# Odd directions' scan states in PSUM, paired logarithms, and a depthwise accumulator in PSUM

## The chip, the cores and the metric

The kernel runs on one core of a Trainium2 chip. The metric is the device time of one execution in microseconds. An execution has five engines that run side by side, each with its own queue: TensorE (PE; PEld is its weight load), VectorE (DVE), ScalarE (ACT), GpSimd (POOL) and SyncE (SP, which here only issues DMAs). They meet through semaphores. GpSimd works in SBUF alone; the other three compute engines also reach PSUM.

## What is computed

Four layers with residuals, each on a group norm of x, for 2 images of 768 channels of 32 x 32 pixels (L = 1024 positions): a selective scan in four directions (layer 0), attention with quantised operands (layer 1), a depthwise 7 x 7 convolution (layer 2) and attention (layer 3). The change touches layers 0 and 2:

```python
# layer 0, b images, K = 4 directions, DI = 1536 channels, N = 16 states
xs = row-major, column-major, and both flipped          # (b, K, DI, L)
delta = softplus(dts + dt_projs_bias)                   # softplus of a projection
A = -exp(A_logs)
def step(h, inp):
    ut, dt, bt, ct = inp
    dA = exp(dt[..., None] * A)
    h = dA * h + (dt * ut)[..., None] * bt[:, :, None, :]
    y = sum(h * ct[:, :, None, :], axis=-1)
    return (h, y)
y = sum over the four directions, each turned back to row-major
# layer 2
y = conv_general_dilated(x, filt, (1, 1), [(3, 3), (3, 3)], feature_group_count=C)   # 7 x 7 per channel
x = x + y
```

## The kernel before

The stages run one after the other, each in a block of its own: group norm, the scan's inputs, `scan`, `scan_out`, then the attention of layer 1, `depthwise`, the attention of layer 3. Only `scan` and `depthwise` change.

**scan.** A tile is one block of 128 channels of one image; there are 2 x 12 = 24 tiles (`TILES`). A tile has `U` = 64 units i, a unit being one state n = i // 4 in one direction k = i % 4. Directions 1 and 3 (odd i) run down the columns, directions 2 and 3 run backwards. For each unit:

- GpSimd (L703) multiplies a broadcast row of B with `dtu` into slot i % 8 of the ring `g` in SBUF, turned for odd k. At the first four units of a tile it first makes `dtu` (L693) from the deltas.
- ScalarE (L634) takes exp(delta * A) into `dA[i % 2]`, one of two PSUM buffers; it may do so once VectorE has scanned unit i - 2 (semaphore `scanned`).
- VectorE (L714, `recur`) runs the recurrence with `dA` and `g` and writes the states over `g`.
- For odd k the states must be turned back to rows: ScalarE (L596, `turn_back`) copies them, read with a stride, into one of `HC` = 2 buffers `back`. It does this for unit i - 2 at unit i, ahead of unit i's exponential for k = 1 and behind it for k = 3. The semaphore is `turned_back`.
- TensorE (L474, `flipped`, eight transposes) adds the unit from `g` (even) or `back` (odd) into the PSUM tile `states`, one sum for each n, and raises `h_used`.

Behind unit k = 1 VectorE multiplies the finished sum of the state before with C (L720, `times_c`) into `prod`; TensorE adds these products into `ysum` late in the tile (`PRODUCTS_AT`), and ScalarE evacuates `ysum` to `yt` at unit 4 of the next tile (L599). Slot i of `g` is free for unit i + 8: even slots when TensorE has flipped them (`h_used`), odd slots when they have been turned back.

The softplus for the next tile's four directions is spread over the units by hand, each step behind the exponential of its unit on ScalarE: `take_raw` (`RAW_AT`, L580 and L581: absolute value and relu of the projection in `ysum`, read turned for odd k, after TensorE's `steps` at `STEPS_AT`), `decay` (`DECAY_AT`, an exponential), `plus` (`PLUS_AT`), `log` (`LOG_AT`, L590), `take_delta` (`DELTA_AT`, L593). TensorE sums the parts in `ysum` in five steps from `ADD_AT`; its last step waits for the logarithm (`logged`). Logarithm and exponential are in different tables of ScalarE, so each logarithm has a table load ahead of it and the next exponential another one.

**depthwise.** A tile is one block of 128 channels of one image, 12 in all. The 49 taps are shared: 21 on VectorE, 11 on GpSimd, 17 on TensorE. VectorE runs its taps one after the other over the accumulator `acc` in SBUF (L1850 the first, L1854 the other 20, each waiting for the one before), then adds GpSimd's sum `rest` (L1862) and TensorE's sum `ps` (L1865) into the residual `xr`. ScalarE scales one window of the padded input for each of GpSimd's taps into a ring of three `term` buffers (L1790), GpSimd adds them into `rest` (L1816), TensorE multiplies windows with diagonal matrices (L1830) which ScalarE makes once for each block of channels (L1770). ScalarE fills the pad for the tile after next's buffer (L1764) once VectorE's last add of the tile before is done (`added`). VectorE copies the next block's taps to `cur` (L1839) behind its third tap of an image 0.

Of the kernel before, what the change touches and what calls it, by code (L numbers as in the profile page):

```python
# [316 lines left out]
def scan(nc, sems, ident_in, w_dt, params, xc_dram, xdbl_dram, y_dram):  # L317
# [10 lines left out]

    U = NK * NS
# [9 lines left out]
    LOG_AT = (22, 30, 38, 46)  # L339
# [12 lines left out]
    def turned(ap):  # L352
        return ap.rearrange("p (a b) -> p b a", a=H)

    def plain(ap):
        return ap.rearrange("p (a b) -> p a b", a=H)
# [4 lines left out]
    with ExitStack() as ctx:  # L361
# [102 lines left out]
        def _(pe):  # L464
# [40 lines left out]
            pe.wait_ge(cleared, 6)  # L505
# [18 lines left out]
            with pe.Fori(0, TILES // 2) as pair:  # L524
                for s in range(2):
                    t = pair * 2 + s
                    for i in range(U):
# [4 lines left out]
                        if k % 2:  # L532
                            pe.wait_ge(turned_back, t * (U // 2) + (i // 2 + 1 + RING // 2))
                            unit = back[:, i // 2 % HC]
                        else:
                            pe.wait_ge(scanned, t * U + (i + 1 + 2))
                            unit = g[:, i % RING]
# [33 lines left out]
        def _(act):  # L571
# [23 lines left out]
            def turn_back(o, i):  # L595
                act.activation(plain(back[:, o % HC]), turned(g[:, i % RING]), ACT.Identity).then_inc(turned_back, 1)  # L596
# [24 lines left out]
            with act.Fori(0, TILES // 2) as pair:  # L621
                for s in range(2):
                    t = pair * 2 + s
                    for i in range(U):
# [4 lines left out]
                        act.wait_ge(scanned, t * U + (i + 1))  # L629
                        if k == 1:  # L630

                            act.wait_ge(h_used, t * U + (i - 2 - 2 * HC + 1 + USED))
                            turn_back((i - 2) // 2, i - 2)
                        act.activation(dA[i % 2][:], delta[:, s, k], ACT.Exp,  # L634
                                       scale=a_par[:, s, k * NS + n:k * NS + n + 1]).then_inc(exp_ready, 1)
                        if k == 3:
                            act.wait_ge(h_used, t * U + (i - 2 - 2 * HC + 1 + USED))
                            turn_back((i - 2) // 2, i - 2)
# [29 lines left out]
            act.wait_ge(scanned, U * TILES + 2)  # L668
# [7 lines left out]
        def _(pool):  # L676

            pool.memset(g[:, RING - 1], 0.0).then_inc(cleared, 1)
            pool.sem_inc(g_ready, 1)
            with pool.Fori(0, NB) as b:  # L680
                with pool.Fori(0, JT // 2) as pair:
                    for s in range(2):
                        t = b * JT + pair * 2 + s
                        for i in range(U):
# [13 lines left out]
                            if k % 2:  # L698
                                pool.wait_ge(turned_back, t * (U // 2) + (i // 2 + 1))
# [7 lines left out]
        def _(v):  # L707
            def recur(i, k, u):
# [5 lines left out]
                v.tensor_tensor_scan(y, x, y, 0.0, ALU.mult, ALU.add).then_inc(scanned, 1)  # L714
# [19 lines left out]
            v.sem_inc(scanned, 2)  # L734
            v.wait_ge(const_loaded, 16)
            v.tensor_scalar(minus[:], ident[:], -1.0, None, ALU.mult).then_inc(cleared, 1)
            v.wait_ge(cleared, 5)
# [5 lines left out]
            v.wait_ge(cleared, 6)  # L743
# [977 lines left out]
def depthwise(nc, sems, xn, xr, filt, ident_in):  # L1721
# [11 lines left out]
    with ExitStack() as ctx:  # L1733
# [4 lines left out]
        acc = a.sb("acc", [P, L])  # L1738
# [3 lines left out]
        ps = [a.ps(f"ps{b}", [P, L]) for b in range(NB)]  # L1742
        i_loaded, filled, padded, cur_ready, diag_ready, multiplied, pooled, summed, tapped, added = (
# [280 lines left out]
```

## Time and profile before

| | before |
|---|---|
| median of 3 runs | 8485.96 us (8483.08 to 8486.02) |
| the profiled execution | 8485.1 us, span 8483.3 us |
| scan stage, first to last evacuation | 698.4 to 5136.0 us |
| depthwise stage | 6700 to 7326 us |
| busy share of the span | PE 79%, DVE 70%, ACT 62%, POOL 52% |

The span is the profiled time from the first to the last instruction; 1.8 us lie around it. An instruction's row gives its length or mean length, and the idle time of its engine just before it with the event that ended it. Neighbouring instructions of an engine overlap a little, so lengths add up to slightly more than the time between starts.

### The profile page before, as it was taken

What the parts mean: (1) busy time and instruction counts of PE and PEld (TensorE: products, weight loads), DVE (VectorE), ACT (ScalarE), POOL (GpSimd) and SP (SyncE); (2) the same over time, 40 slices, a digit from 0 to 9 for tenths busy, and PEclk for the clock granted to TensorE, in tenths of its full rate; (3) what the DMA queues carried; (4) which work ended last, traced back from release to release, by engine and by line L of the source; (5) the groups of instructions that cost most, each with busy time, mean ns of one, the idle gap of its engine ahead of it and who ended that gap; (6) DMA issues with size and microseconds to landing.
All of it is one profiled execution on the core that took longest, in us unless ns stands there. A gap on an engine that the chain in (4) does not pass through costs nothing. (4 is left out here: it accounts for less than half of the span.)

```text
span 8483.3 us, 82342 instructions
## 1 busy us (share of the span) xinstructions
PE 6659.6 (79%) x27762; PEld 3999.5 (47%) x27762; DVE 5924.8 (70%) x4670; ACT 5233.6 (62%) x4759; POOL 4377.1 (52%) x1819
## 2 busy tenths in 40 slices
PE   8987777777777777777777777999788866499999
PEld 3434555555555555555555553444344322245554
DVE  5436888888888888888888884311797599602552
ACT  1127889998888999888889983101686133102551
POOL 0007888888888888888888882100000266300000
PEclk9988888888889888988888888999899887799999
DMA  2111111111111111111111113012211000022112
GB/s 80 69 66 45 50 55 57 55 53 52 57 50 55 58 54 54 54 55 53 56 54 55 55 50 142 34 36 37 42 31 54 4 0 0 18 75 67 45 45 71
DMA packets 192730, 432.94 MB, mean 51 GB/s; under 512 B 70635, under 2 KB 75243, under 8 KB 192188
## 3 DMA queue, kind: packets, MB, share of 16 engines
q1 hardware_dynamic: 192396, 428.64, 15.5%
q8 instruction: 190, 3.11, 0.1%
q14 instruction: 144, 1.18, 0.0%
HBM read 341.15 MB, written 87.43 MB: 51 GB/s over the span
## 5 line engine op out<-in xcount | busy, mean ns | idle before, releaser
L703 POOL TENSOR_TENSOR scan_g<-scan_b_row,scan_dtu 128x1024 f32<-128x1024 f32 x1536 | 3612.5, 2380 | 575.4 <-PE scan_states L474 494.6
L714 DVE TENSOR_TENSOR_SCAN scan_g<-scan_dA,scan_g 128x1024 f32<-128x1024 f32 x1536 | 3463.5, 2280 | 636.6 <-ACT scan_dA L634 619.2
L634 ACT ACTIVATE scan_dA<-scan_delta,scan_a_par 128x1024 f32<-128x1024 f32 x1536 | 1681.7, 1112 | 165.3 <-DVE scan_g L714 164.0
L596 ACT ACTIVATE scan_back<-scan_g 128x1024 f32<-128x1024 f32 x769 | 1543.7, 2007 | 149.8 <-DVE scan_g L714 148.1
L474 PE MATMUL scan_states<-scan_ident,scan_back 128*128 128x128 f32 x6144 | 999.3, 315 | 581.4 <-ACT scan_back L596 580.9
L474 PE MATMUL scan_states<-scan_ident,scan_g 128*128 128x128 f32 x6144 | 965.4, 309 | 577.5 <-DVE scan_prod L720 577.2
L474 PEld LDWEIGHTS scan_states<-scan_ident,scan_back 128*128 128x128 f32 x6144 | 823.5, 163 | 892.4 <-ACT scan_back L596 803.2
L474 PEld LDWEIGHTS scan_states<-scan_ident,scan_g 128*128 128x128 f32 x6144 | 820.7, 161 | 824.3 <-issue 824.3
L1503 DVE TENSOR_REDUCE att_top<-att_ps_s 128x1 f32<-128x1024 f32 x320 | 390.8, 1221 | 245.6 <-PE att_ps_s L1404 211.9
L1854 DVE SCALAR_TENSOR_TENSOR dw_acc<-dw_pad,dw_cur,dw_acc 128x1024 f32<-128x1024 f32 x240 | 556.2, 2318 | 8.4
L1830 PE MATMUL dw_ps<-dw_pad,dw_diag 128*128 128x512 f32 x816 | 382.7, 631 | 185.3 <-ACT dw_diag L1770 104.8
L1488 POOL MEMSET att_turned<- 128x8192 bf16 (+1 forms) x2 | 13.9, 6926 | 985.1 <-POOLq L1169 521.6
L1816 POOL TENSOR_TENSOR dw_rest<-dw_rest,dw_term 128x1024 f32<-128x1024 f32 x120 | 383.7, 3198 | 160.0 <-ACT dw_term L1790 151.8
L720 DVE TENSOR_TENSOR scan_prod<-scan_states,scan_ct 128x1024 f32<-128x1024 f32 x360 | 434.0, 1205 | 10.7 <-PE scan_states L474 4.6
L1413 PE MATMUL att_ps_t<-att_ident,att_prob 128*128 128x128 f32 x2576 | 352.9, 281 | 83.3 <-DVE att_prob L1521 77.3
L474 PE MATMUL scan_ysum<-scan_ident,scan_prod 128*128 128x128 f32 x3080 | 413.8, 288 | 1.4 <-DVE scan_prod L720 1.4
L1413 PEld LDWEIGHTS att_ps_t<-att_ident,att_prob 128*128 128x128 f32 x2576 | 289.8, 143 | 253.2 <-DVE att_prob L1521 177.4
L1812 POOL TENSOR_TENSOR dw_rest<-dw_term 128x1024 f32<-128x1024 f32 x12 | 39.8, 3316 | 709.3 <-ACT dw_term L1790 709.3
L1404 PE MATMUL att_ps_s<-att_k,att_q 96*128 96x512 f32 (+1 forms) x902 | 364.9, 510 | 41.2 <-DMA att_k<-qk 28.0
L1457 ACT ACTIVATE att_prob<-att_ps_s,att_top,att_scale 128x1024 f32<-128x1024 f32 x320 | 384.0, 1200 | 8.0 <-DVE att_top L1505 7.7
L474 PEld LDWEIGHTS scan_ysum<-scan_ident,scan_prod 128*128 128x128 f32 x3080 | 377.8, 150 | 1.6 <-DVE scan_prod L720 1.6
L1425 PE MATMUL att_ps_o<-att_turned,att_val 128*96 128x512 f32 (+1 forms) x944 | 363.1, 506 | 2.4 <-ACT att_turned L1466 1.3
(196 smaller groups left out, 8279.0 us busy)
## 6 DMA issues: line engine op xcount, KB each, us to landing
scan_b_row<-xdbl_dram SPq DMA_DIRECT2D x384, 512.0 KB, 3.6
scan_xc<-xc_dram SPq DMA_DIRECT2D x25, 512.0 KB, 3.1
y_dram<-scan_yt SPq DMA_DIRECT2D x25, 512.0 KB, 5.4
z_dram<-pin_zt SPq DMA_DIRECT2D x24, 512.0 KB, 2.7
xc_dram<-pin_xc SPq DMA_DIRECT2D x24, 512.0 KB, 4.0
out_y<-y_dram SPq DMA_DIRECT2D x4, 3072.0 KB, 11.1
out_z<-z_dram SPq DMA_DIRECT2D x4, 3072.0 KB, 12.3
proj_o<-o SPq DMA_DIRECT2D x8, 1536.0 KB, 6.7
```

What stands on the lines that cost most here:

```text
L474: mm = pe.matmul(out[:, m * P:(m + 1) * P], data[:, m * P:(m + 1) * P], ident[:], start=first and m % (BLOCKS // NH) == 0, stop=last, is_t ...
L596: act.activation(plain(back[:, o % HC]), turned(g[:, i % RING]), ACT.Identity).then_inc(turned_back, 1)
L634: act.activation(dA[i % 2][:], delta[:, s, k], ACT.Exp, scale=a_par[:, s, k * NS + n:k * NS + n + 1]).then_inc(exp_ready, 1)
L703: pool.tensor_tensor(turned(unit) if k % 2 else plain(unit), plain(b_row[:, n % 2]), plain(dtu[:, k]), ALU.mult).then_inc(g_ready, 1)
L714: v.tensor_tensor_scan(y, x, y, 0.0, ALU.mult, ALU.add).then_inc(scanned, 1)
L720: v.tensor_tensor(blocks(prod[:, n % PR]), blocks(states[:]), c.unsqueeze(2).to_broadcast([P, BLOCKS, P]), ALU.mult).then_inc(c_done, 1)
L1413: mm = pe.transpose(ps_t[:, t], prob[:, (i + 1) % 2, t * P:(t + 1) * P], ident[:])
L1457: act.activation(prob[:, nb % 2], ps_s[nb % 2][:], ACT.Exp, scale=scale[:, s:s + 1], bias=top[:, nb % 2, 1:2], accum_out=den[:, nb % 2, 0: ...
L1503: v.reduce_max(top[:, nb % 2, 0:1], ps_s[nb % 2][:], AX.X).then_inc(found, 1)
L1816: pool.tensor_tensor(rest[:, b], rest[:, b], term[:, i % RING], ALU.add).then_inc(pooled, 1)
L1830: mm = pe.matmul(half, diag[:, s, i], window(b, ON_DVE + ON_POOL + i)[:, h * H // 2:(h + 1) * H // 2], start=i == 0, stop=i == ON_PE - 1)
L1854: v.scalar_tensor_tensor(out=rows(acc[:]), in0=window(b, i), scalar=cur[:, s, i:i + 1], in1=rows(acc[:]), op0=ALU.mult, op1=ALU.add).then_ ...
```

## The change

1. In `scan`, `recur` writes an odd unit's states over its exponentials in `dA[1]` (PSUM) and no longer over `g`. `turn_back` reads them there. The exponential of the next odd unit goes to the same buffer, so `turn_back` now stands ahead of the exponential for both odd directions, and the exponential waits for `turned_back`. GpSimd's odd slots of `g` are free once scanned. The starting counts of `scanned` and `cleared` are shifted to fit, and a memset of one slot on GpSimd goes away.
2. `LOG_AT` goes from (22, 30, 38, 46) to (22, 22, 38, 38): the logarithms of two directions run one behind the other.
3. In `depthwise`, `acc` moves from SBUF to PSUM.

```diff
--- before.py
+++ after.py
@@ -336,7 +337,7 @@
     RAW_AT = (6, 10, 14, 18)
     DECAY_AT = (8, 16, 24, 28)
     PLUS_AT = (12, 20, 26, 34)
-    LOG_AT = (22, 30, 38, 46)
+    LOG_AT = (22, 22, 38, 38)
     DELTA_AT = (26, 34, 42, 50)
     ADD_AT = (18, 26, 34, 42)
     SKIP_AT = 50
@@ -502,7 +503,7 @@
             pe.sem_inc(p_done, ADDED)
             pe.sem_inc(skipped, 1)
             pe.wait_ge(const_loaded, 16)
-            pe.wait_ge(cleared, 6)
+            pe.wait_ge(cleared, 5)
             pe.wait_ge(c_loaded, 16 * NB)
             for b in range(NB):
                 for m in range(BLOCKS):
@@ -533,7 +534,7 @@
                             pe.wait_ge(turned_back, t * (U // 2) + (i // 2 + 1 + RING // 2))
                             unit = back[:, i // 2 % HC]
                         else:
-                            pe.wait_ge(scanned, t * U + (i + 1 + 2))
+                            pe.wait_ge(scanned, t * U + (i + 1 + RING))
                             unit = g[:, i % RING]
                         flipped(states, unit, k == 0, k == NK - 1).then_inc(h_used, 1)
                         if i == 0:
@@ -593,7 +594,7 @@
                 act.activation(delta[:, s, k], ysum[:], ACT.Identity).then_inc(delta_ready, 1)
 
             def turn_back(o, i):
-                act.activation(plain(back[:, o % HC]), turned(g[:, i % RING]), ACT.Identity).then_inc(turned_back, 1)
+                act.activation(plain(back[:, o % HC]), turned(dA[i % 2][:]), ACT.Identity).then_inc(turned_back, 1)
 
             def evacuate():
                 act.activation(yt[:], ysum[:], ACT.Identity).then_inc(y_evac, 1)
@@ -626,16 +627,14 @@
                         if i == 0:
                             act.wait_ge(a_made, t * 2 + 2)
                             act.wait_ge(delta_ready, t * NK + NK)
-                        act.wait_ge(scanned, t * U + (i + 1))
-                        if k == 1:
+                        act.wait_ge(scanned, t * U + (i - 1 + RING))
+                        if k % 2:
 
                             act.wait_ge(h_used, t * U + (i - 2 - 2 * HC + 1 + USED))
                             turn_back((i - 2) // 2, i - 2)
+                            act.wait_ge(turned_back, t * (U // 2) + (i // 2 + RING // 2))
                         act.activation(dA[i % 2][:], delta[:, s, k], ACT.Exp,
                                        scale=a_par[:, s, k * NS + n:k * NS + n + 1]).then_inc(exp_ready, 1)
-                        if k == 3:
-                            act.wait_ge(h_used, t * U + (i - 2 - 2 * HC + 1 + USED))
-                            turn_back((i - 2) // 2, i - 2)
                         if i == EVACUATE_AT:
                             act.wait_ge(p_done, t * NS + (ADDED + 1))
                             act.wait_ge(y_stored, t * 16 + 16)
@@ -665,7 +664,7 @@
                         if i == A_AT:
                             act.wait_ge(a_loaded[1 - s], pair * 16 + (16 * (s + 1)))
                             make_a(1 - s, t * 2 + 2)
-            act.wait_ge(scanned, U * TILES + 2)
+            act.wait_ge(scanned, U * TILES + RING)
             act.wait_ge(h_used, U * TILES - 1 - 2 * HC + 1 + USED)
             turn_back(U // 2 - 1, U - 1)
             act.wait_ge(p_done, NS * TILES + (ADDED + 1))
@@ -674,8 +673,6 @@
 
         @block.gpsimd
         def _(pool):
-
-            pool.memset(g[:, RING - 1], 0.0).then_inc(cleared, 1)
             pool.sem_inc(g_ready, 1)
             with pool.Fori(0, NB) as b:
                 with pool.Fori(0, JT // 2) as pair:
@@ -696,7 +693,7 @@
                             if k == 0:
                                 pool.wait_ge(b_loaded[n % 2], t * (8 * NS) + (16 * (n // 2 + 1)))
                             if k % 2:
-                                pool.wait_ge(turned_back, t * (U // 2) + (i // 2 + 1))
+                                pool.wait_ge(scanned, t * U + (i + 1))
                             else:
                                 pool.wait_ge(h_used, t * U + (i + 1 + USED - RING))
                             unit = g[:, i % RING]
@@ -711,7 +708,7 @@
                 x, y = dA[i % 2][:], g[:, i % RING]
                 if k >= 2:
                     x, y = dA[i % 2][:, L - 1::-1], g[:, i % RING, L - 1::-1]
-                v.tensor_tensor_scan(y, x, y, 0.0, ALU.mult, ALU.add).then_inc(scanned, 1)
+                v.tensor_tensor_scan(x if k % 2 else y, x, y, 0.0, ALU.mult, ALU.add).then_inc(scanned, 1)
 
             def times_c(n, c, h_count, p_count):
 
@@ -731,16 +728,16 @@
             v.memset(c_last[:], 0.0).then_inc(d_ready, 1)
             v.memset(ones[:], 1.0).then_inc(cleared, 1)
             v.memset(pick[:], 0.0).then_inc(cleared, 1)
-            v.sem_inc(scanned, 2)
+            v.sem_inc(scanned, RING)
             v.wait_ge(const_loaded, 16)
             v.tensor_scalar(minus[:], ident[:], -1.0, None, ALU.mult).then_inc(cleared, 1)
-            v.wait_ge(cleared, 5)
+            v.wait_ge(cleared, 4)
             v.memset(pick[0:1, :], 1.0).then_inc(cleared, 1)
             v.wait_ge(c_turned, 1)
             for b in range(NB):
                 v.tensor_copy(ct[:, b].rearrange("p n m -> p m n"), blocks(dA[b][:])[:, :, 0:NS]).then_inc(c_ready, 1)
             v.wait_ge(c_ready, NB)
-            v.wait_ge(cleared, 6)
+            v.wait_ge(cleared, 5)
             for b in range(NB):
                 with v.Fori(0, JT // 2) as pair:
                     for s in range(2):
@@ -1735,11 +1732,11 @@
         ident = a.sb("ident", [P, P])
         diag = a.sb("diag", [P, 2, ON_PE, P])
         pad = a.sb("pad", [P, NB, H + 2 * MARGIN, PW])
-        acc = a.sb("acc", [P, L])
         rest = a.sb("rest", [P, NB, L])
         term = a.sb("term", [P, RING, L])
         cur = a.sb("cur", [P, 2, TAPS])
         ps = [a.ps(f"ps{b}", [P, L]) for b in range(NB)]
+        acc = a.ps("acc", [P, L])
         i_loaded, filled, padded, cur_ready, diag_ready, multiplied, pooled, summed, tapped, added = (
             sems(f"dw_{n}") for n in ("i_loaded", "filled", "padded", "cur_ready", "diag_ready", "multiplied",
                                       "pooled", "summed", "tapped", "added"))
```

## Rows read from the trace of the kernel before

**Rows 1.** Window of the scan: length, busy us (and instructions) PE, PEld, DVE, ACT, POOL.

```profile
900.00:1100.00 200.00, 145.07 (x778) 106.05 (x776) 174.07 (x90) 178.99 (x143) 176.25 (x75) 0.89 0.17 56
```

**Rows 2.** Evacuations of ysum: ns min/median/max, first and last start us.

```profile
L599 ACT ACTIVATE scan_yt<-scan_ysum x25: 1004/1026/1035, 698.4 to 5136.0; 128x1024 f32<-128x1024 f32 x25
```

**Rows 3.** Groups by line: count, busy us, mean ns, idle before and its releasers.

```profile
L703 POOL TENSOR_TENSOR scan_g<-scan_b_row,scan_dtu 128x1024 f32<-128x1024 f32 x1536 | 3612.5, 2380 | 575.4 <-PE scan_states L474 494.6 <-ACT scan_back L596 60.8 <-POOL scan_dtu L693 17.3
L714 DVE TENSOR_TENSOR_SCAN scan_g<-scan_dA,scan_g 128x1024 f32<-128x1024 f32 x1536 | 3463.5, 2280 | 636.6 <-ACT scan_dA L634 619.2 <-POOL scan_g L703 2.2
...
L596 ACT ACTIVATE scan_back<-scan_g 128x1024 f32<-128x1024 f32 x769 | 1543.7, 2007 | 149.8 <-DVE scan_g L714 148.1 <-PE scan_states L474 0.8
...
L693 POOL TENSOR_TENSOR scan_dtu<-scan_delta,scan_xc 128x1024 f32<-128x1024 f32 x96 | 254.2, 2648 | 85.3 <-ACT scan_delta L593 80.7 <-POOL scan_g L703 4.7
```

**Rows 4.** Timeline of the scan: start us, length us, engine, line, operation; [idle before].

```profile
1998.84 28.00 POOL L703 TENSOR_TENSOR scan_g<-scan_b_row,scan_dtu 128x1024 f32<-128x1024 f32 x12
...
2010.48 2.29 DVE L714 TENSOR_TENSOR_SCAN scan_g<-scan_dA,scan_g 128x1024 f32<-128x1024 f32 x1 [1.59 <-ACT scan_dA L634]
...
2013.80 4.46 DVE L714 TENSOR_TENSOR_SCAN scan_g<-scan_dA,scan_g 128x1024 f32<-128x1024 f32 x2
...
2063.03 6.64 DVE L714 TENSOR_TENSOR_SCAN scan_g<-scan_dA,scan_g 128x1024 f32<-128x1024 f32 x3
...
2067.60 2.00 ACT L596 ACTIVATE scan_back<-scan_g 128x1024 f32<-128x1024 f32 x1 [0.16 <-DVE scan_g L714]
...
2070.72 2.29 DVE L714 TENSOR_TENSOR_SCAN scan_g<-scan_dA,scan_g 128x1024 f32<-128x1024 f32 x1 [1.05 <-ACT scan_dA L634]
```

**Rows 5.** Depthwise stage: by tile as in rows 2, then timeline as in rows 4.

```profile
L1854 DVE SCALAR_TENSOR_TENSOR dw_acc<-dw_pad,dw_cur,dw_acc x240: 1271/3244/3272, 6709.1 to 7322.0; 128x1024 f32<-128x1024 f32 x120
L1816 POOL TENSOR_TENSOR dw_rest<-dw_rest,dw_term x120: 2982/3209/3382, 6714.0 to 7290.6; 128x1024 f32<-128x1024 f32 x120
L1862 DVE TENSOR_TENSOR xr<-dw_rest,dw_acc x12: 1224/1226/3245, 6763.5 to 7323.3; 128x1024 f32 x8, 128x1024 f32<-128x1024 f32 x4
L1865 DVE TENSOR_TENSOR xr<-xr,dw_ps x12: 1220/1220/1221, 6764.7 to 7324.5; 128x1024 f32 x8, 128x1024 f32<-128x1024 f32 x4
...
6708.35 62.05 PE L1830 MATMUL dw_ps<-dw_pad,dw_diag 128*128 128x512 f32 x136 [13.51 <-ACT dw_pad L1764]
...
6711.65 2.33 DVE L1839 COPY dw_cur<-filters 128x49 f32 x1
...
6768.16 5.06 ACT L1770 ACTIVATE dw_diag<-dw_ident,dw_cur 128x128 f32<-128x128 f32 x17
6768.41 3.06 POOL L1816 TENSOR_TENSOR dw_rest<-dw_rest,dw_term 128x1024 f32<-128x1024 f32 x1 [11.55 <-ACT dw_term L1790]
...
7296.88 26.38 DVE L1854 SCALAR_TENSOR_TENSOR dw_acc<-dw_pad,dw_cur,dw_acc 128x1024 f32<-128x1024 f32 x20
```

**Rows 6.** take_raw's first activation, 100 calls, as in rows 2.

```profile
L580 ACT ACTIVATE scan_t_u<-scan_ysum,scan_bd x100: 1114/1115/1117, 604.2 to 4996.8; 128x1024 f32<-128x1024 f32 x100
```

**Rows 7.** Timeline: flips and take_raw, then a log slot and a handover.

```profile
2005.52 1.97 PE L474 MATMUL scan_states<-scan_ident,scan_back 128*128 128x128 f32 x8 [1.95 <-ACT scan_back L596]
...
2009.41 1.20 PE L474 MATMUL scan_states<-scan_ident,scan_back 128*128 128x128 f32 x8 [0.21 <-ACT scan_back L596]
...
2012.37 1.11 ACT L580 ACTIVATE scan_t_u<-scan_ysum,scan_bd 128x1024 f32<-128x1024 f32 x1 [0.97 <-PE scan_ysum L467]
...
2047.98 1.28 ACT L590 ACT_TABLE_LOAD   x1
...
2054.58 1.11 ACT L634 ACTIVATE scan_dA<-scan_delta,scan_a_par 128x1024 f32<-128x1024 f32 x1
...
2055.82 2.29 DVE L714 TENSOR_TENSOR_SCAN scan_g<-scan_dA,scan_g 128x1024 f32<-128x1024 f32 x1 [0.73 <-ACT scan_dA L634]
```

**Rows 8.** Timeline of the scan stage's prologue, ScalarE.

```profile
644.19 1.05 ACT L587 ACTIVATE scan_t_w<-scan_t_u 128x1024 f32<-128x1024 f32 x1
...
645.27 1.06 ACT L590 ACTIVATE scan_t_l<-scan_t_w 128x1024 f32<-128x1024 f32 x1
```

## Prediction before the run

> **What bounds the kernel now.** Two stages change, scan and depthwise; the rest keeps its instructions and its time. I read the busy time by stage first [rows 1]: in 200 us of the scan VectorE is busy 174.1, ScalarE 179.0, GpSimd 176.3, so no engine is full and the waits decide. The scan's 24 tiles have a period of (5136.0 - 698.4)/24 = 184.9 us, from the first and last of 25 evacuations of ysum [rows 2]. The costliest groups [rows 3] show VectorE's scan idle for 636.6 us, 619.2 of it on ScalarE's exponentials; GpSimd's idle (575.4) is mostly the ring of g being full, which costs nothing.
>
> The timeline shows why [rows 4]. Call four units k0 to k3 a group; 16 make a tile. Bare work of VectorE: scan to next scan (6.64 - 2.28)/2 = 2.18, and from scan k1 over the product to scan k2 3.32 (2010.48 to 2013.80), so 3 x 2.18 + 3.32 = 9.86 a group, 157.8 a tile. Of the other 27.1 us a tile 636.6/24 = 26.5 are the waits of rows 3; 0.6 are left for small operations at unit 40. The longest sits before k1: of three scans from 2063.03 the second, k3, ends at 2063.03 + 2.18 + 2.28 = 2067.49. ScalarE starts the turned copy 0.11 later, copies for 2.00, takes the exponential 1.11, and scan k1 starts at 2070.72, 3.23 after k3's end, where 2.08 would be no wait. That makes a group 2.28 + 3.23 + 3.32 + 2.18 = 11.01 and a tile 176.8 with those 0.6; ScalarE's other work (24 activations and 8 table loads a tile) costs the remaining 8.1.
>
> In the depthwise stage [rows 5] a tap on VectorE takes 1.27 or 3.24 us, median 3.24. In the last tile, begun when GpSimd's adds (last start 7290.6) are over, 20 taps run in 26.38 (1.32 each). GpSimd's add is 3.21, against 2.38 for the same operation in the scan, where VectorE reads one operand from PSUM and one from SBUF [rows 3]. The two slow each other when VectorE's both inputs lie in SBUF. A tile (12 in all: a block of 128 channels of one image) takes (7324.5 - 6764.7)/11 = 50.9.
>
> **The scan, part by part.** The scan of odd units writes over its exponentials, so the turned copy reads PSUM. Its new price is not in the trace as such; the nearest row is take_raw's read of ysum, turned for odd directions and plain for even: 100 calls lie between 1.114 and 1.117 [rows 6]. So turning costs nothing out of PSUM. Plain, without that row's bias, the evacuation takes 1.026 [rows 2]; I take 1.03, between 1.00 and 1.12. The upper bound, the 2.00 of today, is a rival below.
>
> The exponential of the next odd unit now must wait for that copy's end on its own engine: in the prologue an activation that needs the one before it starts 0.03 after its end (645.24, 645.27) [rows 8]. Queued behind this wait is all of ScalarE; VectorE waits for it. New chain from k3's start: 2.28 + 0.11 + 1.03 + 0.03 + 1.11 + 0.13 = 4.69 to k1 (0.13 lies between an exponential's end and its scan, 2055.69 to 2055.82 [rows 7]), then 3.32 + 2.18: 10.19 a group, 163.0 + 0.6 = 163.6 a tile. VectorE still waits 0.3 at k1.
>
> For k3 the copy is moved ahead of its exponential: 2.41 after the last k3's end scan k1 starts, at 4.69 it ends, copy and exponential need 2.41, and k3 is due at 2.41 + 3.32 + 2.18 = 7.91, so 0.8 us is free. What ScalarE does in slot k2 beyond that slack delays k3:
> - Raw slots (units 6, 10, 14, 18). take_raw waits for TensorE's flip of k3 and the projection behind it. The copy ends 1.14 after k3; where TensorE had idled 0.21, its flip of a copy took 1.20 and take_raw began 3.0 after the copy (2009.41 to 2012.37); after 1.95 idle a flip took 1.97, so 3.75 [rows 7]. take_raw starts at 4.15 to 4.9, needs 2.12, then 2.30 for copy and exponential: k3 starts 0.65 to 1.4 late. TensorE will have idled about 2 us, so I take 1.2, near the second row; x 4 = 4.8.
> - Log slots (22, 38). Two logarithms share a pair of table loads: exponential done at 3.40, load 1.28 [rows 7], logs 1.06 + 1.0 [rows 8], copy 1.0, load 1.28, exponential 1.11, handover 0.13: k3 starts at 10.25, 2.35 late; x 2 = 4.7. Two pairs of loads fewer are 5.1 us less of ScalarE per tile, already in this sum. The second logarithm of each pair now runs 8 units earlier; its input is written at units 20 and 34 and TensorE reads it at 30 and 46 as before, so nobody waits for the move.
> - Slots k0 (decay, plus, evacuate) hold one activation of 1.05 in the 1.1 us between exponential and k3's end; slots 26, 34, 42, 50 fit: nothing. Their cover is k0's scan; without it each costs up to 1.05.
>
> Tile: 163.6 + 9.5 = 173.1, so 11.8 x 24 = 283 us saved. Bounds: no extras 163.6 (511 saved); extras and one more us a group lost, 189.1 (101 lost).
>
> Next in line is GpSimd: 12 units in 28.00, 2.33 each [rows 4], plus 4 products of 2.65 [rows 3] and their waits: 149.3 + 10.6 + 0.7 = 160.6 a tile, under 173.1. Its odd slots now come free with the scan and no longer with the copy: earlier. TensorE: odd flips come earlier, and the copy's wait for a back slot (the flip four units ago) now also holds k3's exponential; it cost 0.8 us in the whole run [rows 3], so nothing. SP's loads keep their places and gates. The removed GpSimd memset lies in its wait for the first deltas (80.7 in all four [rows 3]): nothing.
>
> The scan itself writes PSUM over its own input. No row shows VectorE reading and writing one PSUM tile. Nearest rows: 2.28 for PSUM and SBUF into SBUF [rows 3], and 1.22 for an add with either source [rows 5]. I take 2.28 and no change; the other end, one more pass, is the slower rival.
>
> **The depthwise stage.** With acc in PSUM each tap has one SBUF input, the form that ran beside GpSimd without loss in the scan. Value 1.32 (uncontended row), ends 1.27 and 3.24. Per tile: the first tap at most the 1.22 of other full-rate operations; 20 x 1.32 = 26.4; two adds of 1.22; in 5 tiles the copy of taps, 2.33 beside GpSimd (both in SBUF, so it stays): 30.1, or 32.4; in all 7 x 30.1 + 5 x 32.4 = 373. TensorE, hidden so far, is level: 136 matmuls, two tiles, in 62.05 [rows 5], 31.0 a tile, 372 in all. It needs a pad filled and diagonals made during the tile before; in the second tile the diagonals ended at 6773.22, 7.3 us after the first tile's last add (6764.7 + 1.22): on time. GpSimd, after that add, restarts 2.5 later (6768.41) with 8 adds left, 18.8 at 2.35, and loses up to 5.1 to the diagonals in every second tile: done by 26.4, while the taps end at 27.6. On time, by 1.2 us. From 6708.3 about 376 for the coupling, so the end moves from 7325.8 to 7084: 241 saved, say 240.
>
> The add with its source in PSUM, 1.220, and the one from SBUF, 1.224 to 1.226, cost the same here [rows 5]. The Trainium skill, VectorE: DVE Perf Modes, section "The TRN2 errata", gives VectorE a larger fixed cost from PSUM than from SBUF (120 against 58 cycles at 0.96 GHz); an estimate from that page is 0.065 us a tap, 1.3 a tile, 16 us less saved and 7978 in the end.
>
> **Sum.** The profiled execution took 8485.1 around a span of 8483.3; the median shown is 8485.96, so 0.9 more, nothing here. 8485.1 - 283 - 240 = 7962.
>
> **Rivals.**
> - Depthwise gains nothing: a tap that reads and writes one PSUM tile at full rate goes at half rate, 2.3, and the tile stays near 50. For: no row has it. Against: nothing either; the matmuls that accumulate in PSUM are another engine. 8485 - 283 = 8202; chance 0.12.
> - Slower: the scan over its own exponentials pays another pass, 1.06 (2.28 [rows 3] less a 1.22 add [rows 5]). A group is 10.19 + 2 x 1.06 = 12.31, the extras hide, a tile 197.6: 12.7 x 24 = 305 lost and, the same cause holding, no depthwise gain: 8790. It decides from 283/768 = 0.37 us per odd scan. Against: the scan spends two passes' time per element, so reads and writes can alternate. 0.08.
> - The turned read costs 2.00 out of PSUM too: chain 3.38, group 11.16, tile 179.2 + 9.5; 8485 + 91 - 240 = 8336. Rows 6 speak against; 0.04. The Trainium skill, PSUM — Partial Sum Buffer, section "Specifications (TRN2)", warns that non-contiguous patterns in PSUM slow matmuls; ScalarE's turned reads of ysum show no such cost here.
> - ScalarE's extras hide fully: 8485 - 511 - 240 = 7734; 0.06.
> - The extras cost twice as much: tile 182.6, 8485 - 55 - 240 = 8190; 0.06.
> - The forecast, 0.64; its own range 7850 (half the extras hidden, tile 168.4, 396 saved) to 8100 (tile 178.8).
>
> The range 7850 to 8230 takes in the forecast's own, the first rival and the doubled extras. About 0.2% (17 us) is what a measurement tells from no change. Faster: all but the second rival, 0.92, less 0.02 for cases that cancel; slower 0.08.
>
> **What would show it.** Turned copy near 1.03; scan idle before k1 near 0.3; period of evacuations near 173; half the table loads at the logarithm; taps at 1.3 and GpSimd's add at 2.35 side by side; TensorE's blocks in the stage without gaps. Scans of two lengths, or taps of 2.3, would show the forecast wrong.

## The result and the profile after

The changed kernel takes 7975.97 us in the median (7967.97 to 7984.66), a ratio of 0.94 [0.9383, 0.9416] to the kernel before. The forecast was 7962. Its profiled execution took 7976.4 us around a span of 7974.6, so 508.7 us less than the 8485.1 from which the sum was made: about 263 in the scan and 247 in the depthwise stage.

**Scan.** The window, the evacuations and the costliest groups of the changed kernel, to be read beside [rows 1 to 3] (L700 was L703, L711 was L714, L597 was L596, L717 is the product, L720 before; L636 is the exponential, L581 and L582 are `take_raw`, L591 the logarithm):

```profile
900.00:1100.00 200.00, 154.70 (x840) 115.12 (x839) 185.90 (x95) 159.07 (x152) 186.47 (x80) 0.90 0.18 60
```

```profile
L600 ACT ACTIVATE scan_yt<-scan_ysum x25: 1003/1026/1032, 698.2 to 4872.7; 128x1024 f32<-128x1024 f32 x25
```

```profile
L700 POOL TENSOR_TENSOR scan_g<-scan_b_row,scan_dtu 128x1024 f32<-128x1024 f32 x1536 | 3590.8, 2379 | 338.6 <-PE scan_states L475 325.3
L711 DVE TENSOR_TENSOR_SCAN scan_dA<-scan_dA,scan_g 128x1024 f32<-128x1024 f32 x768 | 1758.3, 2289 | 206.4 <-ACT scan_dA L636 203.6
L711 DVE TENSOR_TENSOR_SCAN scan_g<-scan_dA,scan_g 128x1024 f32<-128x1024 f32 x768 | 1743.4, 2270 | 96.7 <-ACT scan_dA L636 96.7
...
L597 ACT ACTIVATE scan_back<-scan_dA 128x1024 f32<-128x1024 f32 x769 | 786.4, 1023 | 517.3 <-DVE scan_dA L711 514.7
...
L717 DVE TENSOR_TENSOR scan_prod<-scan_states,scan_ct 128x1024 f32<-128x1024 f32 x360 | 435.4, 1209 | 50.3 <-PE scan_states L475 45.0
```

The turned copy fell from 2.007 to 1.023 us. The scan in place in PSUM costs 2.289 against 2.270 for the form that writes SBUF. VectorE's scans idle 206.4 + 96.7 = 303.1 us where they idled 636.6. The period of a tile is (4872.7 - 698.2)/24 = 173.9 us, against 184.9 before: 263 us saved in 24. One wait of VectorE has grown: its products wait 50.3 us instead of 10.7, of which 45.0 for TensorE.

The timeline of VectorE and ScalarE shows a plain group and what still breaks it. First come the small operations at unit 40, with GpSimd at work beside them: a copy of C's last column, a sum, and the 128 x 128 diagonal of D with which TensorE adds D times the input. Then come two plain groups:

```profile
1843.61 4.69 POOL L700 TENSOR_TENSOR scan_g<-scan_b_row,scan_dtu 128x1024 f32<-128x1024 f32 x2 [0.49 <-PE scan_states L475]
...
1845.78 0.23 DVE L759 COPY scan_c_last<-scan_ct 128x8 f32<-128x8 f32 x1
1845.92 0.14 DVE L760 TENSOR_REDUCE scan_d_sum<-scan_bd 128x1 f32<-128x4 f32 x1
1846.10 2.28 DVE L762 TENSOR_SCALAR scan_d_diag<-scan_ident,scan_d_sum 128x128 f32<-128x128 f32 x1
1848.30 2.29 DVE L711 TENSOR_TENSOR_SCAN scan_dA<-scan_dA,scan_g 128x1024 f32<-128x1024 f32 x1
...
1856.11 1.02 ACT L597 ACTIVATE scan_back<-scan_dA 128x1024 f32<-128x1024 f32 x1 [1.07 <-DVE scan_dA L711]
1857.17 2.24 ACT L636 ACTIVATE scan_dA<-scan_delta,scan_a_par 128x1024 f32<-128x1024 f32 x2
1858.41 2.30 DVE L711 TENSOR_TENSOR_SCAN scan_dA<-scan_dA,scan_g 128x1024 f32<-128x1024 f32 x1 [0.16 <-ACT scan_dA L636]
...
1868.54 2.30 DVE L711 TENSOR_TENSOR_SCAN scan_dA<-scan_dA,scan_g 128x1024 f32<-128x1024 f32 x1 [0.16 <-ACT scan_dA L636]
```

From k1 to k1 a plain group takes 1868.54 - 1858.41 = 10.13. The diagonal takes 2.28 us and ends (1848.38) as GpSimd's second product does (1848.30). It takes as long in all 24 tiles, against 0.286 in the kernel before:

```profile
L765 DVE TENSOR_SCALAR scan_d_diag<-scan_ident,scan_d_sum x24: 285/286/289, 808.2 to 5064.7; 128x128 f32<-128x128 f32 x24
```

```profile
L762 DVE TENSOR_SCALAR scan_d_diag<-scan_ident,scan_d_sum x24: 2275/2283/2289, 800.4 to 4805.2; 128x128 f32<-128x128 f32 x24
```

Next, the product at a tile's end, a raw slot and a log slot:

```profile
1893.17 1.22 DVE L717 TENSOR_TENSOR scan_prod<-scan_states,scan_ct 128x1024 f32<-128x1024 f32 x1 [1.85 <-PE scan_states L475]
...
1945.72 1.12 ACT L581 ACTIVATE scan_t_u<-scan_ysum,scan_bd 128x1024 f32<-128x1024 f32 x1 [2.32 <-PE scan_ysum L468]
1946.73 1.11 ACT L582 ACTIVATE scan_delta<-scan_ysum,scan_bd 128x1024 f32<-128x1024 f32 x1
1947.73 1.02 ACT L597 ACTIVATE scan_back<-scan_dA 128x1024 f32<-128x1024 f32 x1
1948.79 2.16 ACT L636 ACTIVATE scan_dA<-scan_delta,scan_a_par 128x1024 f32<-128x1024 f32 x2
1949.94 2.30 DVE L711 TENSOR_TENSOR_SCAN scan_dA<-scan_dA,scan_g 128x1024 f32<-128x1024 f32 x1 [1.93 <-ACT scan_dA L636]
...
1966.06 1.28 ACT L591 ACT_TABLE_LOAD   x1
1967.35 2.01 ACT L591 ACTIVATE scan_t_l<-scan_t_w 128x1024 f32<-128x1024 f32 x2
1969.26 1.01 ACT L597 ACTIVATE scan_back<-scan_dA 128x1024 f32<-128x1024 f32 x1
1970.29 1.28 ACT L636 ACT_TABLE_LOAD   x1
1971.59 2.16 ACT L636 ACTIVATE scan_dA<-scan_delta,scan_a_par 128x1024 f32<-128x1024 f32 x2
1972.74 2.30 DVE L711 TENSOR_TENSOR_SCAN scan_dA<-scan_dA,scan_g 128x1024 f32<-128x1024 f32 x1 [2.09 <-ACT scan_dA L636]
```

In this tile the raw slot of unit 14 loses 1.93, as `take_raw` waits 2.32 for TensorE's projection; the other three leave 0.24 idle, and their groups are 0.35 longer than a plain one. Such a long wait at unit 14 comes in 4 of the 24 tiles; in the mean the four raw slots lose 2.2 us a tile. A group with a log slot takes 12.32, so 2.19 more than a plain one. From k1 to k1, in the mean of all tiles, a tile adds up to 16 x 10.13 = 162.1, raw slots 2.2, log slots 4.4, small operations at unit 40 2.3, the product's wait at unit 57 2.0, and 1.2 in the groups that hold the evacuation, a `take_delta` at unit 34 or 50, or the tile's end: 174.2, where the evacuations give 173.9.

**Depthwise.** The tile's rows, to be read beside [rows 5] (L1851 was L1854, L1813 was L1816, L1859 and L1862 were L1862 and L1865), and TensorE's group, whose last numbers are the idle time before it:

```profile
L1851 DVE SCALAR_TENSOR_TENSOR dw_acc<-dw_pad,dw_cur,dw_acc x240: 1274/1290/1291, 6446.9 to 6812.7; 128x1024 f32<-128x1024 f32 x120
L1847 DVE TENSOR_SCALAR dw_acc<-dw_pad,dw_cur x12: 1280/1280/1287, 6445.6 to 6786.2; 128x1024 f32<-128x1024 f32 x12
L1859 DVE TENSOR_TENSOR xr<-dw_rest,dw_acc x12: 1220/1220/1223, 6474.9 to 6814.0; 128x1024 f32 x8, 128x1024 f32<-128x1024 f32 x4
...
L1813 POOL TENSOR_TENSOR dw_rest<-dw_rest,dw_term x120: 2352/2364/2382, 6450.4 to 6802.4; 128x1024 f32<-128x1024 f32 x120
```

```profile
L1827 PE MATMUL dw_ps<-dw_pad,dw_diag 128*128 128x512 f32 x816 | 359.1, 602 | 13.5 <-ACT dw_pad L1761 13.5
```

Taps and GpSimd's adds run side by side at 1.29 and 2.36, where their medians were 3.24 and 3.21. TensorE's only idle time in its 816 matmuls is the 13.5 ahead of the first: one block of 359.1 us. The first tap, which only writes the accumulator, takes 1.280 into PSUM where it took 0.746 into SBUF, 6.4 us in 12 tiles. A tile takes (6814.0 - 6474.9)/11 = 30.8 us instead of 50.9. From the first tap to the end of the last add (6815.2 + 1.2) the stage takes 370.8 us, against 617 before.

### The profile page after: what moved, and what is told of

Read it like the earlier page. It is cut to its first block and busy times, and to the rows that moved or that the text cites. A ratio compares the mean times of both kernels' runs of the same rounds, so it can differ in the third digit from the quotient of the medians.

```text
span 7974.6 us, 82976 instructions
## 1 busy us (share of the span) xinstructions
PE 6539.4 (82%) x27725; PEld 3974.6 (50%) x27762; DVE 5707.2 (72%) x4670; ACT 4472.4 (56%) x4663; POOL 4241.2 (53%) x1818
## 5 line engine op out<-in xcount | busy, mean ns | idle before, releaser
L700 POOL TENSOR_TENSOR scan_g<-scan_b_row,scan_dtu 128x1024 f32<-128x1024 f32 x1536 | 3590.8, 2379 | 338.6 <-PE scan_states L475 325.3
L711 DVE TENSOR_TENSOR_SCAN scan_dA<-scan_dA,scan_g 128x1024 f32<-128x1024 f32 x768 | 1758.3, 2289 | 206.4 <-ACT scan_dA L636 203.6
L636 ACT ACTIVATE scan_dA<-scan_delta,scan_a_par 128x1024 f32<-128x1024 f32 x1536 | 1702.8, 1117 | 310.4 <-DVE scan_g L711 286.3
L711 DVE TENSOR_TENSOR_SCAN scan_g<-scan_dA,scan_g 128x1024 f32<-128x1024 f32 x768 | 1743.4, 2270 | 96.7 <-ACT scan_dA L636 96.7
L475 PE MATMUL scan_states<-scan_ident,scan_back 128*128 128x128 f32 x6144 | 947.8, 305 | 168.4 <-ACT scan_back L597 164.8
L597 ACT ACTIVATE scan_back<-scan_dA 128x1024 f32<-128x1024 f32 x769 | 786.4, 1023 | 517.3 <-DVE scan_dA L711 514.7
L690 POOL TENSOR_TENSOR scan_dtu<-scan_delta,scan_xc 128x1024 f32<-128x1024 f32 x96 | 252.5, 2630 | 675.3 <-ACT scan_delta L594 670.6
L717 DVE TENSOR_TENSOR scan_prod<-scan_states,scan_ct 128x1024 f32<-128x1024 f32 x360 | 435.4, 1209 | 50.3 <-PE scan_states L475 45.0
L475 PE MATMUL scan_ysum<-scan_ident,scan_prod 128*128 128x128 f32 x3080 | 434.5, 297 | 1.4 <-DVE scan_prod L717 1.4
L475 PEld LDWEIGHTS scan_ysum<-scan_ident,scan_prod 128*128 128x128 f32 x3080 | 394.8, 154 | 1.6 <-DVE scan_prod L717 1.6
L1827 PE MATMUL dw_ps<-dw_pad,dw_diag 128*128 128x512 f32 x816 | 359.1, 602 | 13.5 <-ACT dw_pad L1761 13.5
```

Source lines behind the costliest of these rows:

```text
L475: mm = pe.matmul(out[:, m * P:(m + 1) * P], data[:, m * P:(m + 1) * P], ident[:], start=first and m % (BLOCKS // NH) == 0, stop=last, is_t ...
L597: act.activation(plain(back[:, o % HC]), turned(dA[i % 2][:]), ACT.Identity).then_inc(turned_back, 1)
L636: act.activation(dA[i % 2][:], delta[:, s, k], ACT.Exp, scale=a_par[:, s, k * NS + n:k * NS + n + 1]).then_inc(exp_ready, 1)
L700: pool.tensor_tensor(turned(unit) if k % 2 else plain(unit), plain(b_row[:, n % 2]), plain(dtu[:, k]), ALU.mult).then_inc(g_ready, 1)
L711: v.tensor_tensor_scan(x if k % 2 else y, x, y, 0.0, ALU.mult, ALU.add).then_inc(scanned, 1)
L717: v.tensor_tensor(blocks(prod[:, n % PR]), blocks(states[:]), c.unsqueeze(2).to_broadcast([P, BLOCKS, P]), ALU.mult).then_inc(c_done, 1)
```

## Experiments

Each run is timed beside the kernel before on its chip, whose median lay between 8485.1 and 8490.1. **The theory**: scan and depthwise each pay by what the prediction says, a copy out of PSUM that is half as long on the path to VectorE's scan, and taps with one SBUF input; the pairing of the logarithms is part of the first. **Rivals**: the gain comes from the paired logarithms or from less work on ScalarE as such; or the taps gain by something other than the end of their collision with GpSimd.

**One part alone.** The changed kernel with `acc` in SBUF and the logarithms apart, so the scan in place alone:

> Only the scan's states move to PSUM (the turned copy reads there and stands ahead of the next odd exponential); logarithms stay at (22, 30, 38, 46) and the depthwise accumulator in SBUF. Theory (the chain from k3's end through copy and exponential to the next k1 sets the tile): the scan stage is 263 us shorter in the changed kernel; four single-logarithm slots cost about 1.1 us each where two pairs cost 2.1 each, so pairing is worth only some 5 us here: 8230, between 8205 and 8260. Rival (ScalarE's total work sets the tile): 2.6 us more per pair of table loads, 5.1 a tile, 123 in all: about 8345.

8229.35 us, ratio 0.9693 [0.9677, 0.971]: as expected, 260 saved. The depthwise part alone (`acc = a.ps(...)` in the kernel before):

> Only the depthwise accumulator moves to PSUM, on the kernel before. Theory: the stages are independent, so the whole of the depthwise gain (617 us from first tap to last add down to 371) appears: 8239, within 8. Rival: part of it comes from the scan's changes or is lost to the next stage: less than 220 saved.

8242.76 us, ratio 0.9709 [0.9693, 0.9725]: 247 saved. And the pairing alone:

```diff
-    LOG_AT = (22, 30, 38, 46)
+    LOG_AT = (22, 22, 38, 38)
```

> Only LOG_AT changes on the kernel before. Theory (chain): a log slot delays the next k0 by about 0.9 us when it holds one logarithm and about 1.9 when it holds two, 4 x 0.9 against 2 x 1.9 a tile: no change, 8486 within 20. Rival (ScalarE's total work sets the tile of the kernel before, where it was busy 179 of 200 us): two pairs of table loads less, 5.1 us a tile, 123 in all: about 8365.

8551.6 us, ratio 1.0076 [1.0059, 1.0093]: 62 slower, which neither side expected. The table loads at the logarithm fell from 97 to 49, and yet the scan's groups of that run read:

```profile
L714 DVE TENSOR_TENSOR_SCAN scan_g<-scan_dA,scan_g 128x1024 f32<-128x1024 f32 x1536 | 3454.6, 2278 | 679.7 <-ACT scan_dA L634 675.1 <-POOL scan_g L703 2.2
...
L720 DVE TENSOR_TENSOR scan_prod<-scan_states,scan_ct 128x1024 f32<-128x1024 f32 x360 | 432.6, 1202 | 43.8 <-PE scan_states L474 43.4
```

The scans idle 43 us more than in [rows 3] (their busy time is 9 less) and the product another 33 (10.7 before). VectorE's timeline at a pair, from k1 to the next group's k1:

```profile
1877.63 2.29 DVE L714 TENSOR_TENSOR_SCAN scan_g<-scan_dA,scan_g 128x1024 f32<-128x1024 f32 x1 [1.58 <-ACT scan_dA L634]
...
1891.21 2.29 DVE L714 TENSOR_TENSOR_SCAN scan_g<-scan_dA,scan_g 128x1024 f32<-128x1024 f32 x1 [1.61 <-ACT scan_dA L634]
```

Between the two, k3 waits 1.10 and k0 0.68 for ScalarE's long stop, and k1's own wait comes behind them undiminished. In the mean of 24 tiles the groups from units 21 and 37 take 13.57 and 12.59 with two logarithms where they took 12.65 and 11.72 with one, and those from units 29 and 45, now without one, take 11.19 and 11.05 where they took 11.71 and 11.70: 0.6 us a tile lost in all. The product's wait comes at unit 41, 1.8 us in the mean, for TensorE's flip of unit 39; in one tile that flip starts at 1940.02, behind TensorE's adds for the softplus (1.88 us from 1938.30). The rest of the 62, some 0.3 us a tile, is the balance of smaller changes in other groups. So less work on ScalarE as such gained nothing. In the changed kernel the pairing can be taken out again:

> The changed kernel with the four logarithms back in slots 22, 30, 38 and 46, so without the pairing. From the two other parts done alone: 8489 - 260 (scan in PSUM) - 247 (accumulator) = 7982, that is 6 above the changed kernel; 7970 to 7995. Rival one: ScalarE is worked less with half the table loads, and the pairing is worth 48 loads of 1.28 us on the path, 61 us: 8037. Rival two: the pairing costs here what it cost alone, 62 us: 7914.

7981.14 us, ratio 0.9401 [0.9385, 0.9416]: within the noise of the changed kernel. Its groups:

```profile
L711 DVE TENSOR_TENSOR_SCAN scan_dA<-scan_dA,scan_g 128x1024 f32<-128x1024 f32 x768 | 1759.3, 2291 | 231.0 <-ACT scan_dA L636 227.9 <-POOL scan_g L700 3.1
L711 DVE TENSOR_TENSOR_SCAN scan_g<-scan_dA,scan_g 128x1024 f32<-128x1024 f32 x768 | 1743.5, 2270 | 93.0 <-ACT scan_dA L636 93.0
...
L717 DVE TENSOR_TENSOR scan_prod<-scan_states,scan_ct 128x1024 f32<-128x1024 f32 x360 | 434.6, 1207 | 6.7 <-PE scan_states L475 6.7
```

Apart, the logarithms cost 21 us more of idle scans, and paired 44 us more of waiting products. VectorE's small copy at unit 40 settles the balance: 1.16 us here, 0.29 on average in the changed kernel, 24 x 0.87 = 21 us. So the pairing is worth nothing that can be measured: scan alone and accumulator alone give 8489 - 260 - 247 = 7982.

**The copy's price.** The kernel before with its copy out of SBUF read straight on (the turning, and so the order of odd states, is left out):

```diff
-  act.activation(plain(back[:, o % HC]), turned(g[:, i % RING]), ACT.Identity)
+  act.activation(plain(back[:, o % HC]), plain(g[:, i % RING]), ACT.Identity)
```

> The kernel before, with the states still in SBUF, but ScalarE copies odd units plainly instead of turned (the odd directions' outputs are then those of the wrong order: this leaves the turning out). Theory (the copy's 2.00 us is what lengthens the chain, and the stride in SBUF is what lengthens the copy): the copy takes 1.05; a group goes to about 10.15 us; the copy of k1 still stands behind k3's exponential, so extras cost less than in the changed kernel, about 4 us a tile: tile 167, 430 us saved, 8060, between 8020 and 8240. Rival (the place in PSUM or the earlier release of g's odd slots is what gains): the copy stays near 2.0, or it shortens and the time stays above 8400.

8058.31 us, ratio 0.9491 [0.9475, 0.9507]. In this run the copy takes 1.05 (2.007 before), a tile (4709.1 - 699.2)/24 = 167.1:

```profile
L596 ACT ACTIVATE scan_back<-scan_g x769: 1039/1051/1073, 689.5 to 4704.4; 128x1024 f32<-128x1024 f32 x193
```

So it is the turned read out of SBUF that costs a second microsecond, and its length alone is worth 430 us. The scan part alone gets 260, with a tile of (4891.5 - 700.4)/24 = 174.6 in its profiled execution, which took 8245.0. Of these 7.5 us between the two, 3.0 are the small operations of unit 40, which stay at 0.286 and 0.146 here and take 2.28 and 1.16 there. The rest lies mainly in the groups with a logarithm or a raw projection, most of them 0.5 to 1.0 longer there. It fits the order that the shared PSUM buffer asks for, copy before exponential in both odd slots; that order was not run by itself, so this part is argued and not shown. The same edit in the changed kernel:

> The changed kernel whose ScalarE copy reads the scan's PSUM tile straight on instead of turned. It leaves the turning of the state tile out, so the outputs' order is not the reference's. If what the change gained is that a turned read costs nothing extra out of PSUM (1.02 us in the changed kernel, against 2.00 turned and 1.05 plain out of SBUF before), the copy stays at 1.02 and the time within 8 us of 7976. If the turning still costs in PSUM, the copy falls by x and VectorE's tile by up to 32 x: 0.1 us off would be up to 77 us, 7900.

7982.47 us, ratio 0.9405 [0.9389, 0.9421], as expected, with the copies at

```profile
L597 ACT ACTIVATE scan_back<-scan_dA x769: 1001/1023/1042, 690.4 to 4866.6; 128x1024 f32<-128x1024 f32 x193
```

Out of PSUM turned and plain are the same 1.023: turning is free there. Then the copy done twice in the changed kernel, once into a spare buffer:

> The changed kernel with each turned copy done twice (once into a spare buffer), 1.02 us more of ScalarE per odd unit. Theory (the chain through the copy sets the tile): every k1 is 1.0 later, 16 a tile; k3 has 0.8 free in plain groups and none where ScalarE does other work, so about 10 more: 174 becomes 195 to 203, 8480 to 8670. Rival (VectorE's own work or GpSimd's 160.6 a tile sets it and the copy has room): less than 100 us more.

8499.9 us, ratio 1.0009 [0.9999, 1.0018]: 524 us over the changed kernel, 0.68 for each of 768 copies, so most of the copy's length lies on the path.

**Who slows the taps.** The accumulator stays in SBUF, and ten of GpSimd's eleven adds are left out (the sum lacks these taps):

```diff
                         pool.wait_ge(pooled, q + RING)
-                        pool.tensor_tensor(rest[:, b], rest[:, b], term[:, i % RING], ALU.add).then_inc(pooled, 1)
+                        pool.sem_inc(pooled, 1)
```

> The kernel before, accumulator in SBUF, with ten of GpSimd's eleven adds of a depthwise tile left out (it passes the tokens on; those taps are missing from the output). Theory (VectorE and GpSimd hold each other up because both of VectorE's inputs lie in SBUF): with GpSimd nearly idle the taps take 1.3 us in SBUF as well, TensorE's blocks join up as the bound, and the stage ends as with the accumulator in PSUM: 8243, within 12. Rival (taps are faster out of PSUM as such, or wait for something else): most taps stay above 2 us and the time above 8400.

8257.29 us, ratio 0.9723 [0.9707, 0.974], 2 us beyond the expected span; the taps read

```profile
L1854 DVE SCALAR_TENSOR_TENSOR dw_acc<-dw_pad,dw_cur,dw_acc x240: 1271/1285/3262, 6716.6 to 7092.7; 128x1024 f32<-128x1024 f32 x120
```

With GpSimd nearly silent, taps over an accumulator in SBUF run at 1.285 in the median; the 11 that fall beside an add that was left still take up to 3.26. The run saves 233 of the 247 us with the accumulator where it was. So the depthwise gain is the end of that collision, shown from either side.

**What the changed kernel still loses.** The diagonal of D, 2.28 us on VectorE, moved to ScalarE behind the exponential of unit 46:

```diff
-  v.tensor_scalar(d_diag[:], ident[:], d_sum[:], None, ALU.mult).then_inc(d_ready, 1)
+  if i == 46:
+      act.wait_ge(skipped, t + 1)
+      act.wait_ge(d_ready, t * 3 + (1 + 2))
+      act.activation(d_diag[:], ident[:], ACT.Identity, scale=d_sum[:]).then_inc(d_ready, 1)
```

> The changed kernel with the diagonal of D made by ScalarE at unit 46 and no longer by VectorE at unit 40, where it took 2.28 us instead of 0.29 (GpSimd was at work on SBUF beside it). Theory (those 2.2 us lie on VectorE's path): 2.2 x 24 = 53 less: 7923, between 7905 and 7945. Rival (the delay only fills a wait that comes anyway): within 15 of 7976.

7905.15 us, ratio 0.9312 [0.9297, 0.9328]: 71 saved in the median, and 77 between the two profiled executions. The diagonals themselves are 55 of that (24 x 2.28); the products also wait 27 less (23.2 instead of 50.3), so the two together are a little more than what was saved. Then TensorE's raw projections one unit earlier, `STEPS_AT = (3, 6, 10, 14)`:

> The changed kernel with TensorE's projections for directions 1 to 3 behind the flip of k2 (units 6, 10, 14) and no longer behind the flip of k3 (7, 11, 15), which waits for the turned copy. Theory (take_raw waits for TensorE and holds up the copy and exponential of k3): the raw slots' losses of 0.33, 1.93 and 0.33 us a tile go, 2.6 x 24 = 62 less: 7914, between 7895 and 7945. Rival (take_raw's own 2.1 us overrun the slot): no change.

7903.31 us, ratio 0.9307 [0.9291, 0.9322]: 73 saved. The scans idle 272 instead of 303, the product 16.9 instead of 50.3; the raw slots lose 0.4 a tile instead of 2.2. Both, with TensorE's adds of the tile's products spread over one unit more between 51 and 61 (the expectation calls them those of the next tile):

> The changed kernel with three edits of its order: the D diagonal made on ScalarE, the steps of the raw logarithm input one slot earlier, and TensorE's products of the next tile spread so that the last but one stands in slot 60. If the savings add up: 7976 - 71 (diagonal alone) - 73 (steps alone) - about 15 (most of the 23 us that the product still waits for TensorE at the tile's end) = 7817, between 7790 and 7850; one tile then takes (7817 - 7976)/24 + 173.9 = 167.3 us. If the two savings are the same slack of VectorE counted twice, the time stays with the better of the two, 7890 to 7910. GpSimd's 64 products of a group at 2.38 and its flips set a tile of 160.6 us at the least, so under 7660 is excluded.

7884.29 us, ratio 0.9289 [0.9274, 0.9305]: neither the sum (7817) nor the better of the two. The product's wait, which each edit had cut, could be cut once only (25.9 here), and the small copy of C's last column ran into GpSimd:

```profile
L763 DVE COPY scan_c_last<-scan_ct x24: 215/1904/1929, 797.7 to 4706.7; 128x8 f32<-128x8 f32 x24
```

Its median was 0.216 in the changed kernel; for eight elements a row it is now 1.9 us. Last, that copy written as a reduction over one element, without the spread of the products:

```diff
-  v.tensor_copy(c_last[:], ct[:, b, NS - 1, :]).then_inc(d_ready, 1)
+  v.tensor_reduce(c_last[:], ct[:, b, NS - 1, :].unsqueeze(2), AX.X, ALU.max).then_inc(d_ready, 1)
```

> The changed kernel with the diagonal on ScalarE, the steps one slot early, the products left where they were, and VectorE's small copy of the last column of C written as a reduction over one element. In the run with three moves that copy took 1.21 us on average (29.0 us in 24), 0.29 in the changed kernel. If it is a copy from SBUF to SBUF that waits for GpSimd's instruction, and a reduction does not (the reduction beside it takes 0.14), 22 us go: 7884 - 22 = 7862, and with the products in their old slots (they waited 16.9 us with the early steps alone, 25.9 with the spread) another 9: 7853, between 7840 and 7868. If any small VectorE instruction waits there, whatever its kind, the time stays at 7875 to 7890.

```profile
L763 DVE TENSOR_REDUCE scan_c_last<-scan_ct x24: 134/135/138, 794.0 to 4699.5; 128x8 f32<-128x8 f32 x24
```

7867.44 us, ratio 0.9273 [0.9258, 0.9289], the fastest version, 108 us under the changed kernel. All 24 reductions take 0.135, so it is the copy's form that waits, not every small instruction. The second part of the expectation missed: the product waits 38.1 us here, 12 more than with the spread. Spread and reduction together were not run, so what the spread alone gives stays open.

## Why the prediction came out as it did

The time lies 14 us over the forecast: the scan saved 263 where 283 stood, the depthwise stage 247 where 240 stood. That it is so near is in part luck, since errors of some 4 us a tile in the scan cancel.

- **The copy and the chain** held: 1.023 for 1.03, 0.04 from copy to exponential for 0.03, the scan in place at 2.289. A plain group takes 10.13 instead of 10.19, 1.0 us a tile better.
- **Raw slots** were over-priced: 2.2 instead of 4.8 in the mean. Most lose 0.35; a long wait for TensorE is rare (4 of 24 tiles at unit 14). The run with earlier projections shows that cause: take_raw waits 40 us for TensorE instead of 102, and the scans idle 31 us less.
- **Log slots** came to 4.4 for 4.7. But "two pairs of loads fewer" gain nothing: alone the pairing costs 62 us, and in the changed kernel it gains nothing that can be measured.
- **"0.6 are left for small operations at unit 40"** failed, by 1.7 us a tile. In the kernel before, the diagonal falls into a pause of GpSimd, whose ring is full (1919.41 to 1919.70 in one tile, where GpSimd idles from 1918.31 to 1919.66), and takes 0.286. In the changed kernel GpSimd is amid two products there, and in all 24 tiles the diagonal takes 2.28. The speed of the loop is not what decides: with the plain copy a tile takes 167.1, less than here, and the diagonal still falls into a pause and takes 0.286; with the copy done twice a tile takes 195.5, and the small copy ahead of the diagonal takes 1.70 in the median. What counts is where in GpSimd's work the instruction falls. The prediction asked what GpSimd needs in a tile and not what GpSimd's work does to VectorE. The Trainium skill, SBUF — State Buffer, section "Who interferes with whom", names copies and `tensor_scalar` among the VectorE instructions that can hold or wait for a pair of ports which GpSimd shares; it has `tensor_reduce` on trn2 as free of that. By that rule the diagonal and the small copy can wait and the reduction need not; the runs agree: 2.28, up to 1.9, and 0.135.
- **Slots that "fit: nothing"** failed by 1.2 us a tile: beside a plain group, the one with the evacuation takes 0.3 more, those with a `take_delta` at units 34 and 50 0.2 each, and the one at the tile's end 0.5.
- **"TensorE ... so nothing"** failed: the product at unit 57 waits for the flip of unit 55, which TensorE starts at 1892.01, behind products of the same tile that it adds for 1.91 us from 1890.26. The wait is 1.85 in the row above, and the group is 2.0 us longer in the mean.
- **Together**: 3.9 better (1.0, 2.6 and 0.3) against 4.9 worse (1.7, 1.2 and 2.0) leave 1.0 of the 1.1 us a tile by which 174.2 lies over 173.1.
- **Depthwise** went by its steps but for one: 18 and 20 taps in a row take 1.32 each, as in the last tile of before. The copy of taps, "both in SBUF, so it stays" at 2.33, takes 1.06 in the median, some 6 us less in 5 tiles, which is most of the 7 by which the stage saved more. TensorE was sized at 31.0 a tile from a block at a granted clock of 0.96; kept busy throughout, it took 29.9, with 0.98 of the full 2.4 GHz granted over the stage. That left VectorE's 370.8 as the end.
- The rivals fell: the scan over its own input is one pass no dearer, the turned read is 1.023, the taps are not at half rate, and ScalarE's extras neither hide nor double (6.6 of 9.5 us a tile). The Trainium skill, VectorE: DVE Perf Modes, section "The TRN2 errata", has a larger fixed cost for a source in PSUM; the estimate from its figures makes a tap with its accumulator in PSUM some 0.065 us longer. The rows have 1.290 against 1.285 beside a nearly silent GpSimd, and 1.220 against 1.226 for the add. The 7978 that followed from it lies near the measured time by accident, since the depthwise stage saved more than forecast, not less.

## What to carry to other kernels

Ask of a tile that one engine reads in another order where it lies: moving it to the memory in which the turned read costs no more than a plain one halved that engine's copy here. Price each small VectorE instruction twice, with GpSimd idle and with GpSimd busy, since any change of the loop's timing can move it out of the pause in which it was cheap; and measure parts alone before crediting them, as a part that halves an engine's overhead can still cost time.

## What was not expected of the hardware

A turned read of a 128 x 1024 fp32 tile costs ScalarE 2.007 us out of SBUF, 1.051 read straight on, and 1.023 either way out of PSUM. VectorE reads and writes one PSUM tile in one instruction as fast as one in SBUF (2.289 against 2.270 for the scan, 1.290 against 1.285 for the tap), but the first tap, which only writes it, takes 1.280 against 0.746. A VectorE copy of 8 elements a row takes 0.146 us in a pause of GpSimd and up to 1.9 beside its work, a reduction that moves the same elements 0.135 in each of 24 tiles.
